# Group norm and first 3x3 convolution in one stage, with the column scan's pixels stored by halves

### What is the reference?

```python
xr = run_bidir(rows of x, row weights)       # selective scans in both directions, along the rows
xc = run_bidir(columns of x, column weights) # the same along the columns
x_rec = 0.5 * (xr + xc)
xg = x_rec.reshape(b, 4, c // 4, h, w)       # group norm over 4 groups of 16 channels, per image
xg = (xg - mu) * lax.rsqrt(var + 1e-05)
x2 = silu(xg.reshape(b, c, h, w) * gn_w + gn_b) + x
# next layer; w1 and w2 are made from origin_weight, P_weight and new_param
y1 = conv3x3(x2, w1)
a1 = relu(batchnorm(y1, bn1_gamma, bn1_beta))  # mean and variance over all 8 images
y2 = batchnorm(conv3x3(a1, w2), bn2_gamma, bn2_beta)
out = relu(y2 + x2)
```

### What does the change do?

In the scan's column half, the two column halves of a tile are stored so that each channel has the upper 64 pixels of its 8 columns in one run of 2 KB and the lower 64 in the next: ACT's copy out of PSUM reorders 64-element pieces (`take_out`), and each unit's store writes two runs of 1 KB per channel. Norm and first convolution are one stage, behind the weights. The column part is loaded in four pieces of 32 columns into two buffers; the residual x is loaded directly into the bordered image, where the normalised pixels are added to it; each half's missing border row is sent over from the other half by a small DMA (`send_over`); TensorE convolves this image where it lies, and it is also stored as x2 for the end stage. The column adds of the next image stand between the statistics of this one's quarters on DVE.

```diff
@@ -312,10 +312,15 @@
             def load_c(h, m):
                 sp.dma_start(c_rep[:, m, :], states(spill["bc"][h][NS:2 * NS, :], m)).then_inc(s_c[m], 16)
-            def store(tile, h, taken):
+            def store(tile, h, taken, columns):
                 sp.wait_ge(s_evac, taken)
                 dst = rec[bass.ds(tile, 1)].rearrange("n c p -> (n c) p")
-                sp.dma_start(dst[:, px(h)], o_sb[:, :]).then_inc(s_store, 16)
+                if columns:
+                    sp.dma_start(dst.rearrange("c (f x) -> c f x", f=2)[:, :, 256 * h:256 * h + 256],
+                                 o_sb[:, :].rearrange("c (f x) -> c f x", f=2)).then_inc(s_store, 16)
+                else:
+                    sp.dma_start(dst[:, px(h)], o_sb[:, :]).then_inc(s_store, 16)
...
+            def take_out(columns):
+                src, to = p_bank[0:CH, :], o_sb[:, :]
+                if columns:
+                    src = src.rearrange("c (s f p) -> c s f p", f=2, p=64)
+                    to = to.rearrange("c (f s p) -> c s f p", f=2, p=64)
+                nc.scalar.copy(to, src).then_inc(s_evac, 1)
...
-def norm_stage(nc, xs, rec, x2, gn, consts):
+def norm_conv_stage(nc, xs, rec, x2, y1, w, gn, bn, consts, out_affine):
...
         rows = [sb(f"n_rows{n}", [P, HP]) for n in range(2)]
-        res = [sb(f"n_res{n}", [P, HP]) for n in range(2)]
-        colp = sb("n_cols", [P, HP])
+        colp = [sb(f"n_cols{n}", [P, HP // PIECES]) for n in range(2)]
+        img = [sb(f"n_img{n}", [P, ROWS, W]) for n in range(2)]
+        out = sb("n_out", [P, 2, 4 * HALF])
...
+            def load_rows(b, n):
+                at_least(sp, s_x2, b - 1)
                 for h in range(2):
-                    dst = colp[64 * h:64 * h + 64, :].rearrange("c (t r p) -> c t r p", r=SEQS, p=64)
-                    src = rec[bass.ds(TILES + b * 16, 16)].rearrange("t c (r p) -> c t r p", p=SIDE)
-                    for t in range(16):
-                        sp.dma_start(dst[:, t], src[:, t, :, 64 * h:64 * h + 64]).then_inc(s_col, 16)
-            def store(b, n):
-                sp.wait_ge(s_res, b + 1)
-                for h, dst in enumerate(both_halves(x2[bass.ds(b, 1)])):
-                    sp.dma_start(dst, res[n][64 * h:64 * h + 64, :]).then_inc(s_out, 16)
-            load(0, 0)
-            load(1, 1)
+                    sp.dma_start(rows[n][64 * h:64 * h + 64, :].rearrange("c (t p) -> c t p", p=PX),
+                                 rec[b * 16 + 8 * h:b * 16 + 8 * h + 8].rearrange("t c p -> c t p")
+                                 ).then_inc(s_rows[n], 16)
+            def load_cols(b, k):
+                at_least(sp, s_sum, PIECES * b + k - 1)
+                tile = TILES + b * 16 + TILE_COLS * k
+                for h in range(2):
+                    src = rec[tile:tile + TILE_COLS].rearrange("t c x -> c t x")
+                    sp.dma_start(colp[k % 2][64 * h:64 * h + 64, :].rearrange("c (t x) -> c t x", x=HALF),
+                                 src[:, :, HALF * h:HALF * h + HALF]).then_inc(s_col[k % 2], 16)
+            def load_x(b, n):
+                at_least(sp, s_conv, BLOCKS // 2 * (b - 1))
+                at_least(sp, s_x2out, 32 * (b - 1))
+                at_least(sp, s_halo[n], 32 * (b // 2))
+                for h in range(2):
+                    for k in range(8):
+                        tile = b * 16 + 8 * h + k
+                        sp.dma_start(img[n][64 * h:64 * h + 64, 1 + SEQS * k:1 + SEQS * (k + 1), 1:1 + SIDE],
+                                     xs[tile:tile + 1].rearrange("t c (r w) -> (t c) r w", w=SIDE)
+                                     ).then_inc(s_x[n], 16)
+            def send_over(b, n):
+                sp.wait_ge(s_x2, b + 1)
+                sp.dma_start(img[n][0:64, ROWS - 1, 1:1 + SIDE], img[n][64:128, 1, 1:1 + SIDE]
+                             ).then_inc(s_halo[n], 16)
+                sp.dma_start(img[n][64:128, 0, 1:1 + SIDE], img[n][0:64, ROWS - 2, 1:1 + SIDE]
+                             ).then_inc(s_halo[n], 16)
+            def store_image(b, n):
+                for h, to in enumerate(both_halves(x2[b:b + 1])):
+                    sp.dma_start(to.rearrange("c (r w) -> c r w", w=SIDE),
+                                 img[n][64 * h:64 * h + 64, 1:1 + SIDE // 2, 1:1 + SIDE]
+                                 ).then_inc(s_x2out, 16)
+            def store_quarter(b, q):
+                sp.wait_ge(s_copy, BLOCKS * b + 4 * q + 4)
+                for h, half in enumerate(both_halves(y1[b:b + 1])):
+                    sp.dma_start(half[:, 4 * q * HALF:4 * (q + 1) * HALF],
+                                 out[64 * h:64 * h + 64, q % 2, :]).then_inc(s_out[q % 2], 16)
+            load_rows(0, 0)
+            load_cols(0, 0)
+            load_cols(0, 1)
+            sp.wait_ge(s_zero, 2)
+            load_x(0, 0)
+            load_cols(0, 2)
+            load_cols(0, 3)
+            load_rows(1, 1)
+            load_x(1, 1)
             for b in range(BATCH):
-                store(b, b % 2)
+                n = b % 2
+                more = b + 1 < BATCH
+                send_over(b, n)
+                if more:
+                    load_cols(b + 1, 0)
+                    load_cols(b + 1, 1)
+                store_image(b, n)
                 if b + 2 < BATCH:
-                    load(b + 2, b % 2)
-            sp.wait_ge(s_out, 32 * BATCH)
+                    load_rows(b + 2, n)
+                store_quarter(b, 0)
+                if more:
+                    load_cols(b + 1, 2)
+                store_quarter(b, 1)
+                if more:
+                    load_cols(b + 1, 3)
+                store_quarter(b, 2)
+                store_quarter(b, 3)
+                if b + 2 < BATCH:
+                    load_x(b + 2, n)
+            sp.wait_ge(s_x2out, 32 * BATCH)
+            for n in range(2):
+                sp.wait_ge(s_out[n], 64 * BATCH)
...
+            for n in range(2):
+                nc.vector.memset(img[n][:, :, :], 0.0).then_inc(s_zero, 1)
+            dve.wait_ge(s_w, 64)
+            def add_cols(b, n, k):
+                if k == 0:
+                    dve.wait_ge(s_rows[n], 32 * (b // 2 + 1))
+                dve.wait_ge(s_col[k % 2], 32 * (2 * b + k // 2 + 1))
+                part = rows[n][:, :].rearrange("p (h w) -> p h w", w=SIDE)[:, :, WIDTH * k:WIDTH * (k + 1)]
+                nc.vector.tensor_tensor(part, part, colp[k % 2][:, :].rearrange("p (w h) -> p h w", w=WIDTH),
+                                        ALU.add).then_inc(s_sum, 1)
+            def normalize(b, n):
                 c = CHAIN * b
-                dve.wait_ge(s_rowx[n], 32 * (b - n) + 64)
-                dve.wait_ge(s_col, 16 * 32 * (b + 1))
-                nc.vector.tensor_tensor(rows[n][:, :].rearrange("p (h w) -> p h w", w=SIDE),
-                                        rows[n][:, :].rearrange("p (h w) -> p h w", w=SIDE),
-                                        colp[:, :].rearrange("p (w h) -> p h w", w=SIDE),
-                                        ALU.add).then_inc(s_sum, 1)
-                dve.wait_ge(s_sum, b + 1)
+                dve.wait_ge(s_sum, PIECES * (b + 1))
                 for t in range(HP // HALF):
                     ins = nc.vector.bn_stats(stats[:, t, :], rows[n][:, t * HALF:(t + 1) * HALF])
                 ins.then_inc(s_bn, 1)
                 dve.wait_ge(s_bn, c + 1)
                 nc.vector.bn_aggr(mv[:, :], stats[:, :, :]).then_inc(s_bn, 1)
                 dve.wait_ge(s_bn, c + 2)
...
-                nc.vector.tensor_tensor(res[n][:, :], res[n][:, :], rows[n][:, :],
-                                        ALU.add).then_inc(s_res, 1)
-            dve.wait_ge(s_w, 32)
-            over_images(dve, image)
+                dve.wait_ge(s_x[n], 256 * (b // 2 + 1))
+                nc.vector.tensor_tensor(inside(n), inside(n),
+                                        rows[n][:, :].rearrange("p (h w) -> p h w", w=SIDE),
+                                        ALU.add).then_inc(s_x2, 1)
+            def measure(b, q):
+                for m in range(4 * q, 4 * q + 4):
+                    dve.wait_ge(s_copy, BLOCKS * b + m + 1)
+                    nc.vector.bn_stats(c_stats[:, b * BLOCKS + m, :],
+                                       out[:, q % 2, (m % 4) * HALF:(m % 4 + 1) * HALF]).then_inc(s_stat, 1)
+            for k in range(PIECES):
+                add_cols(0, 0, k)
+            for b in range(BATCH):
+                normalize(b, b % 2)
+                for q in range(4):
+                    measure(b, q)
+                    if b + 1 < BATCH:
+                        add_cols(b + 1, (b + 1) % 2, q)
...
+                pe.wait_ge(s_x2, b + 1)
+                pe.wait_ge(s_halo[n], 32 * (b // 2 + 1))
+                for m in range(BLOCKS // 2):
+                    at_least(pe, s_copy, BLOCKS * b + 2 * m - 6)
+                    for t in range(KTAPS):
+                        dy, dx = divmod(t, 3)
```

(172 more changed lines are left out.)

1 line of the change is left out of this document (removed).

### Where does the old version spend its time?

How to read it: one execution, slowest core, us unless ns; L and a number is a source line. 1 busy time by engine, 2 the same in 40 slices (tenths; PEclk the granted TensorE clock), 3 DMA queues, 4 the chain that set the end, 5 groups by cost and what they waited for, 6 DMA issues and landing times. The chain is left out here.

```text
span 28326.5 us, 285110 instructions
## 1 busy us (share of the span) xinstructions
PE 18128.9 (64%) x62778; PEld 5308.2 (19%) x62778; DVE 25923.5 (92%) x24083; ACT 16975.7 (60%) x23653; POOL 25540.9 (90%) x11268
## 2 busy tenths in 40 slices
PE   6666666666666666666666666666666666663383
PEld 1111111111111111111111111111111111110141
DVE  8999999999999999999999999999999999996211
ACT  5666666666666666666666666666666666663132
POOL 8999999999999999999999999999999999994000
PEclk8888888878888888888888888888888888886696
DMA  5555555555555555555555555555555555557757
GB/s 187 198 199 200 199 200 199 198 198 200 198 198 198 198 198 199 198 199 198 201 200 198 198 199 199 198 199 198 198 199 198 199 198 200 199 199 185 152 119 177
DMA packets 1896823, 5506.87 MB, mean 194 GB/s; under 512 B 346354, under 2 KB 610306, under 8 KB 1882258
## 3 DMA queue, kind: packets, MB, share of 16 engines
q1 hardware_dynamic: 1894792, 5485.39, 57.7%
HBM read 4678.99 MB, written 805.60 MB: 194 GB/s over the span
## 5 line engine op out<-in xcount | busy, mean ns | idle before, releaser
L781 POOL TENSOR_TENSOR drive<-du_rep,b_rep 128x1024 f32<-128x1024 f32 x8192 | 19145.8, 2368 | 307.5 <-DVE state L714 176.8
L714 DVE TENSOR_TENSOR_SCAN decay<-decay,drive 128x512 f32<-128x512 f32 x10752 | 12622.8, 1212 | 128.7 <-POOL drive L781 53.1
L584 ACT ACTIVATE decay<-delta_rep,a_neg 128x1016 f32<-128x1016 f32 x8192 | 8993.6, 1106 | 591.0 <-DMA delta_rep<-delta_spread 451.0
L445 PE MATMUL y_bank<-read,sel_f 128*32 128x512 f32 x32768 | 5368.9, 786 | 2015.0 <-DVE gated L736 1800.5
L727 DVE TENSOR_TENSOR read<-decay,c_rep 128x1024 f32<-128x1024 f32 (+1 forms) x5632 | 6491.6, 1153 | 0.0
L714 DVE TENSOR_TENSOR_SCAN state<-decay,drive 128x512 f32<-128x512 f32 x5120 | 6162.9, 1204 | 0.2 <-ACT decay L584 0.2
L794 POOL TENSOR_TENSOR read<-state,c_rep 128x1024 f32<-128x1024 f32 x2560 | 6053.2, 2365 | 0.1
L580 ACT COPY decay<-zeros 128x8 f32<-128x8 f32 x5632 | 946.5, 168 | 6923.9 <-DVE read L727 6877.8
L422 PE MATMUL p_bank<-e_one,sel_f 128*128 128x512 f32 x2048 | 1601.7, 874 | 2818.9 <-ACT e_one L565 2641.0
L399 PE MATMUL p_bank<-xt,taps 128*128 128x512 f32 x4096 | 2090.2, 632 | 989.8 <-ACT u L530 514.0
L409 PE MATMUL p_bank<-u,to_dt 128*128 128x512 f32 x2048 | 1517.0, 831 | 1868.4 <-ACT vpos L535 1250.9
(11 more groups left out here) (92 smaller groups left out, 14508.4 us busy)
## 6 DMA issues: line engine op xcount, KB each, us to landing
du_rep<-du_spread SPq DMA_DIRECT2D x2048, 512.0 KB, 6.2
delta_rep<-delta_spread SPq DMA_DIRECT2D x2048, 512.0 KB, 5.6
b_rep<-bc_spread SPq DMA_DIRECT2D x2048, 512.0 KB, 7.6
c_rep<-bc_spread SPq DMA_DIRECT2D x2048, 512.0 KB, 4.3
du_spread<-e_log SPq DMA_DIRECT2D x512, 512.0 KB, 2.7
delta_spread<-e_one SPq DMA_DIRECT2D x512, 512.0 KB, 3.6
xt<-in_xs SPq DMA_DIRECT2D x1024, 128.0 KB, 3.5
bc_spread<-bc SPq DMA_DIRECT2D x1024, 64.0 KB, 1.6
```

Source lines behind the costliest of these rows:

```text
L445: mm = nc.tensor.matmul(y_bank[32 * j:32 * j + 32, :], gather, read[:, (ROW * m + j) % READ_RING, px(d)], start=(m == 0 and d == FWD), sto ...
L584: nc.scalar.activation(inner(place[:, :]), inner(delta_rep[:, j, :]), ACT.Exp, scale=a_neg[s][:, ROW * j + m:ROW * j + m + 1]).then_inc(s_ ...
L714: nc.vector.tensor_tensor_scan(to[:, ::step], decay[PLACE[h][q]][:, px(d)][:, ::step], drive[:, q % DRIVE_RING, px(d)][:, ::step], 0.0, AL ...
L781: nc.gpsimd.tensor_tensor(drive[:, q % DRIVE_RING, :], du_rep[h][:, j, :], b_rep[:, m, :], ALU.mult).then_inc(s_drive, 1)
```

### How fast was the old version?

| | |
|---|---|
| time, median of 3 | 28339.8 us (28336.45 to 28341.01) |
| profiled execution, its own time | 28328.42 us |
| its span | 28326.5 us |
| busy: PE, DVE, ACT, POOL | 64%, 92%, 60%, 90% of the span |
| mean granted TensorE clock | 0.799 of full speed |
| moved | 5506.87 MB, mean 194 GB/s |

### Faster or slower?

Run time went down by 1.2%.

The changed kernel takes 27984.4 us (median of 4, 27979.18 to 27986.64) against 28339.7 us: 355 us less, ratio 0.9875 with a 95% interval of 0.9857 to 0.9892. Its profiled execution took 27986.64 us (span 27985.0); the profiled one of before lay 11 us under its median, so the spans of the two traces differ by only 341.5 us. It moved 5473.38 MB, 33.5 MB less: that is the second reading of x2.

The account below looks back on a forecast made before the run. Norm was taken as DMA-bound, first convolution as TensorE-bound; joined, 105 us for the first image, 770 for seven periods and 73 to close make 948 instead of 1253: 305 us less, 28,035 us, range 27,970 to 28,100.

Parts of the forecast that it names:

- periods: Joined stage: seven image periods of 110 us each, 770 us in all.
- first image: Start of the joined stage: the first image until the first matmul, 105 us.
- last convolution with its closing chain: End of the joined stage: convolving the last image and the chain that closes it, 73 us.
- The scan was counted as unchanged: Scan, 25860 us of DVE and GpSimd work: another store and a reordered ACT copy, counted as zero.
- The fear that 1 KB stores or the reordered PSUM copy would lengthen the 256 column units: Scan: strongest way to the other side; 1.4 us per unit (360 us) would be needed for 28,395 us; slower 0.02.
- The serial chain of an image: Joined stage: column add 3.5, statistics 9.6, Silu 7.2, residual add 8.7, small operations and rows 8, matmuls 62: 99 us.
- the 8 us estimated for the rest: Within the chain of one image: small operations and the sent-over rows, an estimated 8 us.
- the 11 us put on top of the chain: Joined stage: sent-over rows and quarters' stores queue behind bulk transfers, so 110 us per image instead of 99.
- DMA was given 97 to 109 us per image: Joined stage: 21 MB per image at 192 to 217 GB/s, the rates of the norm and the end stage.
- The fewer bytes: Joined stage: an image moves 21 MB where the two separate stages moved 25 MB.
- TensorE's clock was expected to recover: Joined stage: clock falls to 0.50 while TensorE idles, recovers within a few us, included in the 110 us.

### Why was the prediction right?

The main cause of the 355 us is the overlap: the norm's loads and stores, which took 700 us with TensorE idle, now run beside the convolution's matmuls, which took 553 us with DMA at 0.59. The joined stage takes 908.5 us instead of 1253. When SP was made to hold all transfers until an image was convolved, with the same bytes and instructions, the kernel took 28448.6 us: 464 us more, more than the whole gain (that run also took from the convolution the overlap that it had before, so it shows the cause and not its size). The layout of the column part (2 KB runs instead of 256 B) is the smaller part: alone, in the separate norm, it gave 57 us; undone in the joined kernel it cost 53 us. Joining alone, with x2 no longer read back, gave 301 us, and 301 + 57 is the 355 measured, within 3 us. How the 301 us divide between the overlap and the bytes saved was not tested; an estimate stands below.

- The forecast was 28,035 us and 305 us less; 27984.4 us and 355 us less came out, inside the range of 27,970 to 28,100 but only 14 us from its lower end. The traces differ by 341.5 us, some 14 us less than the medians, mostly because the profiled execution of before lay 11 us under its median. So of the 50 us between forecast and result, 40 lie in the joined stage: 908.5 us instead of 948, made up of periods shorter by 51 us, a first image longer by 9 and a last convolution with its closing chain of 75 us instead of 73. These two overruns, 11 us together, hid part of the 51.
- The scan was counted as unchanged. It is: 25857 us beside 25860, and unchanged too when the new store and copy were put alone into the old kernel. The fear that 1 KB stores or the reordered PSUM copy would lengthen the 256 column units by 1.4 us each found nothing.
- The serial chain of an image, from its first matmul to the next image's, was put at 99 us. It is 102.6 us on average and 103.0 in the period that was taken apart: matmuls 64.4 (62 in the forecast), last copy and its statistics 3.1, column piece 3.6, statistics 9.6, small operations 3.8, Silu 7.2, residual add 8.7, sent-over rows 2.5. The terms from rows were right but for the matmuls, 2.4 us longer, because of the clock (last point of this list); the 8 us estimated for the rest were 9.4.
- The step that was mis-sized is the 11 us put on top of the chain, to 110 us a period, for sent-over rows and quarter stores that "queue behind bulk transfers". The stores do queue, but off the path. ACT waited 18.2 us in a period for a quarter's store, while TensorE went on, since PSUM holds two quarters and the two before them had already been copied out; the copying caught up by the time of the last matmuls, with 1.1 us to spare in the period taken apart and 0.4 to 1.1 in the next four. DMA had run empty 4 us before the rows were sent over (busy 0.00), so that they took 2.5 us. Seven periods came to 719 us instead of 770.
- DMA was given 97 to 109 us per image. It was 96% busy at 206 GB/s, which would make any reader call it the limit. It was not: without the store of x2 (166 GB/s, 83% busy) the period was 102.5 us, and with 9.6 us more of DVE work it grew by 9.9 us. The changed kernel's own last period, with DMA at 52%, took 102.4 us. The kernel stands close to the point where it would be: with 256 B runs in the column part DMA was 100% busy in one period, and the periods averaged 109.1 us.
- The first image was put at 105 us and took 114. Its pixels were ready at 26098.4, but SP was in 48 us of issues of the next image's x until 26101.4, and the sent-over rows then queued behind those bytes. The issues, from SP's timeline of the changed kernel:

```profile
26053.38 48.00 SPq L943 DMA_DIRECT2D n_img<-in_xs  x16
26101.42 1.85 SPq L949 DMA_DIRECT2D n_img<-n_img  x1
26103.32 0.60 SPq L951 DMA_DIRECT2D n_img<-n_img  x1
```

  The first matmul came at 26110.1, 11.8 us after the pixels, where the later images need 2.5 us. This is the queueing of the sent-over rows that the prediction feared for every image, in the one place where it occurs.
- The fewer bytes (33.5 MB in all, x2 not read again) were counted as part of the gain. The run without x2's store shows only that taking off still more bytes is worth nothing. The bytes saved by the change are another matter: an image moves five parts of 4.2 MB, which keep DMA busy for 96% of 102.6 us, and a sixth, x2 read back, would by that need 118 us (an estimate), 15 us more than the chain. Over the images this would be some 100 us of the gain. No run tried it.
- TensorE's clock was expected to recover within a few us after each pause. It did: TensorE paused for some 38 us, the granted clock was 0.50 late in the pause and in the first 2.3 us of matmuls, and 1.00 from some 5 us after the first one. The first pair of blocks took 10.4 us from the first matmul (26213.7) to its copy (26224.1), the next 7.7 us: 2.6 us per image, part of the 64.4.

For the layout, the Trainium skill ("DMA: Bandwidth & Descriptors", section "Why small descriptors are slow (HBM only)") gives a fixed overhead of about 3 cycles for each packet, beside the 8 that a 256-byte descriptor needs. By that alone, an estimate, the column part would take 11/8 of its bare time in 256 B runs and 67/64 in 2 KB runs, 1.31 times as long. The traces come near it: between the residual adds of the first and the last image the separate norm's period fell from 80.6 to 73.6 us with the layout alone, 7.0 us; 4.2 MB at 206 GB/s are 20.4 us, so the part went, by this estimate, from about 27.4 to 20.4, 1.34 times. The layout also took the separate norm's column loads from 32 DMAs per image to 2, which no run tells apart from the length of the runs.

### What carries over to other kernels?

Two neighbouring stages, one held by transfers and one by TensorE, are candidates for joining. Here the joined stage took 908.5 us instead of 1253; that it would pay without the saved bytes too is only estimated (a period of 118 us). Size the joined period as the larger of DMA's time and the serial chain, add a wait on top only if the buffers (here PSUM) cannot hold what piles up behind it, and price filling and draining apart. DMA that is 96% busy is not thereby the limit; take bytes away, and lengthen the chain, before calling it so. TensorE still idles 38 us per image behind its last matmul, but a shorter chain alone would gain little: DMA is busy for some 98 us of each period (96% of 102.6), so only about 4 us per image are free before it sets the pace. Beyond that, chain and bytes would have to shrink together; this is an estimate and was not tried.

### What did the runs show of the hardware beyond what was expected?

Short runs cost most where DMA was already nearly full. In the joined kernel with 256 B column runs the periods grew by 6.5 us on average, about what the short runs had cost in the separate norm (7.0 us), although DMA had been idle 4% of the period with long runs. It had been expected that most of the cost would be hidden there (0 to 4 us). The trace shows how it reached the chain: SP issues in order, 8 column loads kept it in its issues for 25.7 us, and a quarter's store that was ready at 26370.4 left at 26397.4. With 2 KB runs the store of that quarter left within 0.1 us of its copies.

The length of the runs is not what held SP by itself. In the last period of the same kernel, where DMA was only 57% busy, 8 such loads took 8.6 us of issue, ACT waited for no store, and the period was 103.2 us, 0.8 more than with 2 KB runs; the five fuller periods averaged 110.3 us, 7.7 more. So the cost came where short runs met a full DMA, and hardly elsewhere. How much of the 7.7 us is SP's issuing and how much DMA's own time was not separated.
